# A graph layer and an Euler-step layer on eight cores: the spread of c_n as two wide products, and splits moved between ScalarE, GpSimd and VectorE

## The chip, the cores and the metric

The kernel runs on the 8 NeuronCores of one Trainium2 chip. Every core runs the same program on its own turn of the batches. The metric is the device time in microseconds of the slowest core; lower is better.

## The reference

`x` is 16 batches of 512 nodes by 128 features, `adj` a 512 by 512 sparse weighted adjacency matrix. Two layers follow each other, each with a residual and a layer norm:

```
A = adj + I;  deg = colsum(A) + rowsum(A) - diag(A);  dinv = rsqrt(deg)
A_hat = A * dinv[:, None] * dinv[None, :]
agg = A_hat @ x                                   # per batch
h   = relu(batchnorm(agg @ W1.T + b1))            # statistics over all batches and nodes
g   = batchnorm(h @ W2.T + b2)
x1  = layernorm(x + g)

h0  = x1 @ fc_in_w.T + fc_in_b
w_eff = w * clip(d, 0, 1) @ w.T;  alph = sigmoid(alpha_train)
8 times: h0 += 1/8 * (alph * 0.5 * (adj @ h0 - h0) + h0 @ w_eff - h0 + x1)
out = layernorm(x1 + h0)
```

## The kernel before

Nodes lie as T = 4 tiles of 128, hidden features as FH = 2 tiles of 128. Every core does the first layer for all B = 16 batches, since the batch norms need them, and the second for its own two (OWN = 2). The batches go in 8 pairs (PAIRS) where the norm's relu and the second weight are applied.

Most products are made in three passes. A float32 matrix is split into a high part in the rounded type F32R (`_hi`) and the remainder (`_lo`); `split_mm` (line 993 is its matmul) does high by high, high by low and low by high. ScalarE usually makes the high part (a copy), VectorE or GpSimd the low part (a subtraction). Where no split is at hand, a product runs on float32 operands directly (lines 1164 and 1173 in `project`, `W2_32` with `zT`).

The order on each engine is written out by hand, with semaphores between the engines. In order of time:

* **Start.** TensorE runs `wake_clock` products of zeros (512 columns) while data arrives. R's powers (`r_power`, `r_powers`, `r_low`) are powers of w_eff. `spread(bank[3], c_n_hi, c_n_lo, ...)` lays the per-node factor c_n out as a row over all partitions: eight products of 128 columns, each with its own stationary operand. Degrees come from transposes on TensorE (L1100) and sums on VectorE (L708) and ScalarE (L465, `colsum_ready`). GpSimd adds the identity to the diagonal blocks of A_T (L366, `eye_added`). Then VectorE copies X_hi[0] (L718), takes the reciprocal (L719), makes Ah_hi[0] (L721), X_lo[0] (L723), the four Ah_lo (L726), dinv's split (L729, L731) and X_lo[1] (L733).
* **Aggregation.** `aggregate_first` does batch 0 in the order in which operands come; `spread` of dinv follows it. Then for every batch b: `aggregate(b)` and `hidden(b - 1)`.
* **Square.** `p_square(u)` computes row tile u of P2, the square of the Euler step's matrix P, into bank u. It is also the filler of the waits around the batch norms. ScalarE makes `P2_hi[u]` and a float32 copy `P2_32[u]` (`p2_high`, `p2_store`), GpSimd makes `P2_lo[u]` (`p2_low`, L427). `p2_low(2)` and `p2_low(3)` stand behind `pool.wait_ge(x_scaled, 1)`.
* **Relu and second weight.** `relu(j, f, ...)` (L574) on ScalarE, splits of h on VectorE and ScalarE (`h_high`, L578), and `project(j)` on TensorE. In pairs 1 to 6 the first batch runs in float32 and the second split; in pairs 0 and 7 the f = 1 tile runs in float32 and f = 0 split.
* **x1.** `x_plus_y` (L876), statistics (L882, L887), `x_normalize` (L900) writes x1_32 with four VectorE instructions, `x1_high` (L618) is ScalarE's, `x1_low` (L907) VectorE's. TensorE transposes x1_32 (L1203), and x1T is split too (L622, L911) before it meets the G matrices (`two_levels`).
* **Steps.** Three rounds of `times_p2`, TensorE throughout.
* **End.** Per node tile: statistics, root on ScalarE (L659), factors, normalize. ScalarE normalizes tiles 0 to 2 (`y_normalize`, L654), VectorE tile 3 (L980). SyncE stores tiles 0 to 2 and half of tile 3, ScalarE's queue the other half.

Of the kernel before, what the change touches and what calls it, by code (L numbers as in the profile page):

```python
# [17 lines left out]
F32 = mybir.dt.float32  # L18
F32R = mybir.dt.float32r
# [26 lines left out]
def gnn_core(nc, x, adj_t, adj, vectors, weights, out):  # L46
# [12 lines left out]
    with ExitStack() as ctx:  # L59
# [3 lines left out]
        def at(name, kb, shape, dt=F32):  # L63
            return nc.alloc_sbuf_tensor_at(name, shape, dt, offset=base + int(kb * 1024))
# [105 lines left out]
        center = at("center", 85.5, [P, P], F32R)  # L170
        g_tmp = at("g_tmp", 87.5, [P, 2, STEPS, D])
# [20 lines left out]
        def sem(name):  # L192
            return ctx.enter_context(nc.semaphore(name))
# [17 lines left out]
            "al_ready", "c_ready", "c_row_mm", "c_row_ready"))  # L211
        Pn_scaled, PT_scaled, c_d_ready, eye_scaled = (sem(n) for n in (
# [4 lines left out]
        P2_mm, P2_stored, P2_ready = sem("P2_mm"), sem("P2_stored"), sem("P2_ready")  # L217

# [24 lines left out]
        y_mom, y_sd, y_norm, out_act, out_dve = (sem(n) for n in ("y_mom", "y_sd", "y_norm", "out_act", "out_dve"))  # L243
# [48 lines left out]
        def relu_count(j, f, to):  # L292

            before = 0 if j == 0 else 2 * j + 2
            return before + f + 1 + (FH * (to - 1) if j in (0, PAIRS - 1) else 0)
# [43 lines left out]
        def _(pool):  # L339
# [18 lines left out]
            for t in range(T):  # L358

                diag = A_T[:, t, t * P:(t + 1) * P]  # L360
                pool.wait_ge(colsum_ready, t + 1)
                if t < 2:
                    pool.wait_ge(A_sum_ready, 1)
                else:
                    pool.wait_ge(A_tr, t)
                pool.tensor_tensor(diag, diag, ident[:], ALU.add).then_inc(eye_added, 1)  # L366
# [59 lines left out]
            def p2_low(u):  # L426
                pool.tensor_tensor(P2_lo[:, u], P2_32[:, u], P2_hi[:, u].bitcast(F32), ALU.subtract).wait_op(  # L427
                    P2_stored, u + 1, GE).then_inc(P2_ready, 1)

            p2_low(0)  # L430
            p2_low(1)
            pool.wait_ge(x_scaled, 1)
            p2_low(2)
            p2_low(3)

        @block.scalar
        def _(act):
# [25 lines left out]
            for t in range(T):  # L463
                act.wait_ge(adj_t_in[t], 16)
                act.activation(sum_junk[:, t], A_T[:, t], ACT.Copy, accum_out=cs[:, t:t + 1]).then_inc(colsum_ready, 1)  # L465
            act.activation(sd, deg, ACT.Sqrt).wait_op(deg_ready, 1, GE).then_inc(sd_ready, 1)
# [59 lines left out]
            def p2_high(u):  # L526
                act.activation(P2_hi[:, u], bank[u], ACT.Copy).wait_op(P2_mm, u + 1, GE)
# [54 lines left out]
            for b in range(2):  # L582
                for f in range(FH):
                    relu(0, f, b, b + 1)
            for j in range(1, PAIRS):
                if j == PAIRS - 1:
                    act.wait_ge(z_stored, FH * B)
                    for b in range(2):
                        for f in range(FH):
                            relu(j, f, b, b + 1)  # L590
                    break
                for f in range(FH):
                    relu(j, f, 0, 2)
                if j == SLOTS - 1:

                    act.wait_ge(PT_ready, T)
                if j >= SLOTS:

                    act.wait_ge(o_done, 2 * (j - SLOTS + 1))
                if j in SPLIT_PAIRS:  # L600
                    h_high(j)

            p2_high(0)
            p2_store(0)
            act.activation(v2e, mv2[:, 1:2], ACT.Sqrt, bias=eps).wait_op(bn2_var, 1, GE).then_inc(bn2_sd, 1)
            act.activation(y_T[:, 1], o_bank(PAIRS - 1, 1), ACT.Identity, bias=t2, scale=s2).wait_op(
                bn2_ready, 1, GE).then_inc(yT_ready[1], 1)
            for u in (1, 2):
                p2_high(u)
                p2_store(u)  # L610
# [47 lines left out]
            for t in range(T):  # L658
                act.activation(rs_y[:, 0, t], mv_y[:, t, :, 1], ACT.Sqrt, bias=eps).wait_op(  # L659
                    y_mom, t + 1, GE).then_inc(y_sd, 1)  # L660
                if t:

                    for b in range(OWN):
                        last = y_normalize(t - 1, b)
                    last.then_inc(out_act, 1)
# [4 lines left out]
        def _(dve):  # L670
            links = [0]

            def linked(instruction):
# [14 lines left out]
                dve_link, n, GE).then_inc(c_ready, 1)  # L688

# [21 lines left out]
            for part in range(3):  # L711
# [5 lines left out]
            dve.wait_ge(*x_arrived(0))  # L717
            dve.tensor_copy(X_hi[:, 0], x_tile(0)).then_inc(X0_hi_ready, 1)  # L718
# [4 lines left out]
            dve.tensor_tensor(X_lo[:, 0], x_tile(0), X_hi[:, 0].bitcast(F32), ALU.subtract).wait_op(  # L723
                X0_hi_ready, 1, GE).then_inc(X0_split, 1)
            for t in range(T):
# [3 lines left out]
            n = linked(dve.tensor_copy(dinv_hi, dinv).wait_op(dinv_ready, 1, GE))  # L729

            dve.tensor_tensor(dinv_lo, dinv, dinv_hi.bitcast(F32), ALU.subtract).wait_op(  # L731
                dve_link, n, GE).then_inc(dinv_ready, 1)
            dve.tensor_tensor(X_lo[:, 1], x_tile(1), X_hi[:, 1].bitcast(F32), ALU.subtract).wait_op(  # L733
# [122 lines left out]
            for e in range(2):  # L856
                o_stats(PAIRS - 2, e)
            for e in range(2):
                o_stats(PAIRS - 1, e)
# [11 lines left out]
                bn2_ready, 1, GE).then_inc(yT_ready[0], 1)  # L871

# [59 lines left out]
            n = x_moments(1, range(0, 1))  # L932
            x1_low(0, 1)
            n += x_moments(1, range(1, T))
# [30 lines left out]
            for t in range(T):  # L965
# [11 lines left out]
                last.then_inc(y_mom, 1)  # L977
            inverse = y_inverse(T - 1)
# [6 lines left out]
        def _(pe):  # L985
# [39 lines left out]
            def aggregate_first():  # L1025
# [13 lines left out]
                product(0, False, X_hi, Ah_lo, Ah_ready, 1)  # L1039
                product(3, True, X_hi, Ah_hi, Ah_hi_ready, 3)  # L1040
# [66 lines left out]
            pe.wait_ge(c_ready, 1)  # L1107
            spread(bank[3], c_n_hi, c_n_lo, range(T)).then_inc(c_row_mm, 1)
            r_power(1)
            pe.wait_ge(A_sum_ready, 1)  # L1110
# [10 lines left out]
            pe.wait_ge(dinv_ready, 2)  # L1121
            spread(bank[5], dinv_hi, dinv_lo, range(T)).then_inc(dinv_row_mm, 1)
# [25 lines left out]
            def project(j):  # L1148
# [6 lines left out]
                for e in range(2):  # L1155
# [10 lines left out]
                    elif j in SPLIT_PAIRS:  # L1166
# [98 lines left out]
            pe.wait_ge(P2_ready, T)  # L1265
# [86 lines left out]
```

## Time and profile before

| what | value |
|---|---|
| median of 3 runs | 173.09 us (172.95 to 173.10) |
| profiled execution, its own time | 173.5 us |
| span of its slowest core (first to last instruction) | 172.0 us |
| spans of its eight cores | 170.3 to 172.0 us |
| TensorE busy | 162.2 us, 94% |
| VectorE busy | 115.1 us, 67% |
| ScalarE busy | 105.7 us, 61% |
| GpSimd busy | 64.3 us, 37% |

The profiled execution's time is 1.5 us more than the span of its slowest core: what lies ahead of the first instruction and behind the last. In the rows, PE is TensorE, PEld its weight loads, DVE VectorE, ACT ScalarE, POOL GpSimd, SPq and ACTq the DMA issues of SyncE and ScalarE. L993 is line 993 of the kernel. Times are in us from the start of the span, mean durations in ns.

### The profile page before, as it was taken

The numbers are of one execution on the slowest core, as the hardware profiler recorded it, in microseconds if no ns is written. First come the engines' busy times: TensorE is split into PE (matmuls) and PEld (weight loads), VectorE is DVE, ScalarE is ACT, GpSimd is POOL, SyncE is SP. The second block draws the span as 40 slices with busy tenths as digits, with TensorE's granted clock in tenths as the row PEclk, the third lists the DMA queues.
The fourth block names the chain that finished last, engine by engine and source line by source line (L and its number), as shares of the span: only waits on it lengthen the run. The fifth ranks groups of instructions, "written<-read, shape, count | busy, mean of one in ns | idle before, by whom it ended". The sixth has DMA issues, their size and how long they took to land.

```text
span 172.0 us, 2458 instructions; the slowest of 8 cores (170.3 to 172.0 us)
## 1 busy us (share of the span) xinstructions
PE 162.2 (94%) x804; PEld 131.2 (76%) x804; DVE 115.1 (67%) x244; ACT 105.7 (61%) x227; POOL 64.3 (37%) x68
## 2 busy tenths in 40 slices
PE   4999999999999999999999999999989999999980
PEld 3876788788888888888666655668669889999980
DVE  2379889799777787668966999958994123211263
ACT  5538459989968888766489999907842123201142
POOL 6150229988888888795500000143410000000000
PEclk9999999999999999999999999999999999999999
DMA  6669522222124100000000000000000000000003
GB/s 101 218 155 306 168 67 63 61 61 61 61 65 136 49 0 2 0 4 0 0 0 0 0 0 0 6 0 0 0 0 0 4 0 0 0 4 0 0 11 111
DMA packets 4043, 7.36 MB, mean 43 GB/s; under 512 B 448, under 2 KB 1216, under 8 KB 3904
## 3 DMA queue, kind: packets, MB, share of 16 engines
q1 hardware_dynamic: 3888, 7.15, 15.2%
q8 instruction: 6, 0.10, 0.2%
q10 hardware_dynamic: 144, 0.07, 0.1%
q14 instruction: 5, 0.04, 0.1%
HBM read 6.69 MB, written 0.52 MB: 42 GB/s over the span
## 4 chain that ended last, share of the span: by engine, by line
PE 80%; DVE 12%; DMA 3%; ACT 2%; issue 1%; SPq 0%; DVEq 0%; ACTq 0%
PE banks L993 66%; PE banks L1164 6%; DMA A_T<-adj_t 3%; PE banks L1173 2%; PE banks L1100 2%; DVE Ah_lo L726 2%; DVE x L900 1%; DVE x_lo L907 1%; PE banks L1067 1%; DVE st_y L971 1%; DVE st_x L882 1%; ACT zT L574 1%; DVE small L807 1%; PE banks L1209 1%; PE banks L1211 1%
## 5 line engine op out<-in xcount | busy, mean ns | idle before, releaser
L993 PE MATMUL banks<-Ah_hi,X_hi 128*128 128x512 f32 x60 | 23.6, 394 | 0.0
L993 PE MATMUL banks<-Ah_lo,X_hi 128*128 128x512 f32 x60 | 23.4, 390 | 0.0
L993 PE MATMUL banks<-Ah_hi,X_lo 128*128 128x512 f32 x60 | 23.4, 390 | 0.0
L574 ACT ACTIVATE zT<-zT,small 128x1024 f32<-128x1024 f32 (+1 forms) x20 | 19.9, 1056 | 0.4 <-DVE small L817 0.4
L369 POOL TENSOR_TENSOR X_lo<-X_ring,X_hi 128x512 fp32r<-128x512 f32 x12 | 16.0, 1335 | 10.4 <-ACT X_hi L446 10.4
L766 DVE TENSOR_TENSOR ag_lo<-ag,ag_hi 128x512 fp32r<-128x512 f32 x15 | 17.3, 1153 | 3.7 <-ACT ag_hi L480 2.6
L770 DVE BATCH_NORM_STATS2 st<-zT 128x6 f32<-128x512 f32 x28 | 19.0, 681 | 0.0
L487 ACT ACTIVATE zT<-banks 128x512 f32<-128x512 f32 x32 | 17.4, 588 | 2.5 <-DVE st L780 2.4
L480 ACT ACTIVATE ag_hi<-ag 128x512 fp32r<-128x512 f32 x15 | 9.5, 633 | 12.6 <-DVE ag L762 12.6
L762 DVE TENSOR_TENSOR ag<-banks,dinv_row 128x512 f32<-128x512 f32 x16 | 11.0, 688 | 8.9 <-PE banks L993 8.9
L949 DVE TENSOR_TENSOR V_lo<-banks,V_hi 128x256 fp32r<-128x256 f32 x12 | 4.7, 423 | 15.6 <-ACT V_hi L647 15.6
L647 ACT ACTIVATE V_hi<-banks 128x256 fp32r<-128x256 f32 x12 | 4.4, 383 | 16.1 <-PE banks L993 16.1
L993 PE MATMUL banks<-V_hi,P_hi 128*128 128x256 f32 x48 | 13.6, 283 | 0.0
L993 PE MATMUL banks<-V_hi,P_lo 128*128 128x256 f32 x48 | 13.6, 283 | 0.0
L993 PE MATMUL banks<-V_lo,P_hi 128*128 128x256 f32 x48 | 13.6, 283 | 0.0
L993 PEld LDWEIGHTS banks<-Ah_hi,X_hi 128*128 128x128 f32 x60 | 11.3, 188 | 2.6 <-POOL X_lo L369 0.2
L993 PEld LDWEIGHTS banks<-Ah_lo,X_hi 128*128 128x128 f32 x60 | 11.3, 188 | 2.4
L993 PEld LDWEIGHTS banks<-Ah_hi,X_lo 128*128 128x128 f32 x60 | 11.3, 188 | 2.1
L391 POOL TENSOR_TENSOR G<-G,g_tmp 128x384 f32<-128x384 f32 (+3 forms) x15 | 12.7, 869 | 0.3
L823 DVE BATCH_NORM_STATS2 st<-banks 128x6 f32<-128x512 f32 x16 | 11.1, 693 | 1.7 <-PE banks L993 1.7
L993 PE MATMUL banks<-ag_lo,W_hi 128*128 128x512 f32 x30 | 11.8, 393 | 0.0
L993 PE MATMUL banks<-ag_hi,W_hi 128*128 128x512 f32 x30 | 11.8, 393 | 0.0
(222 smaller groups left out, 432.8 us busy)
## 6 DMA issues: line engine op xcount, KB each, us to landing
X_ring<-x SPq DMA_DIRECT2D x14, 256.0 KB, 2.9
A_T<-adj_t SPq DMA_DIRECT2D x4, 256.0 KB, 5.6
A_n<-adj SPq DMA_DIRECT2D x1, 1024.0 KB, 8.9
X_own<-x SPq DMA_DIRECT2D x2, 256.0 KB, 4.1
out<-y_out SPq DMA_DIRECT2D x3, 128.0 KB, 1.8
raw<-weights SPq DMA_DIRECT2D x1, 320.0 KB, 4.7
vec<-vectors SPq DMA_DIRECT2D x1, 73.5 KB, 2.0
out<-y_out ACTq DMA_DIRECT2D x1, 64.0 KB, 1.8
```

The costliest lines, as they stand in the source:

```text
L369: pool.tensor_tensor(X_lo[:, b % 2], x_tile(b), X_hi[:, b % 2].bitcast(F32), ALU.subtract).wait_op(X_hi_ready, b, GE).then_inc(X_split, 1)
L391: added = pool.tensor_tensor(G_32[:, slots], G_32[:, slots], g_tmp[:, m % 2, slots], ALU.add)
L480: act.activation(ag_hi[:, b % 2], ag_32[:, b % 2], ACT.Copy).wait_op(ag32_ready, b + 1, GE).then_inc(ag_hi_ready, 1)
L487: act.activation(zT[:, f, b], z_bank(b, f), ACT.Copy).wait_op(z_done, FH * b + f + 1, GE).then_inc(z_stored, 1)
L574: act.activation(z, z, ACT.Relu, bias=t1[:, f:f + 1], scale=s1[:, f:f + 1]).then_inc(h_ready, 1)
L762: dve.tensor_tensor(ag_32[:, b % 2], bank[b % 2], dinv_row[:], ALU.mult).wait_op(agg_done, b + 1, GE).then_inc(ag32_ready, 1)
L766: dve.tensor_tensor(ag_lo[:, b % 2], ag_32[:, b % 2], ag_hi[:, b % 2].bitcast(F32), ALU.subtract).wait_op(ag_hi_ready, b + 1, GE).then_inc ...
L770: return dve.bn_stats(st1[:, f, b], zT[:, f, b]).wait_op(z_stored, FH * b + f + 1, GE)
L823: dve.bn_stats(st2[:, 2 * j + e], o_bank(j, e)).wait_op(o_done, 2 * j + e + 1, GE).then_inc(o_read, 1)
L949: dve.tensor_tensor(V_lo[:, i % 2, t], v_cols(i, t).rearrange("p (b d) -> p b d", d=D), V_hi[:, i % 2, t].bitcast(F32), ALU.subtract).wait_op(
L993: done = pe.matmul(dst, w, m, start=begin, stop=end, skip_group_check=shared)
L1164: last = pe.matmul(o_bank(j, e), W2_32[:, f], zT[:, f, 2 * j], start=f == 0, stop=f == FH - 1).wait_op(h_ready, relu_count(j, f, 2), GE)
```

## The change

* The spread of c_n: VectorE multiplies the identity, repeated four times, by c_n_hi and by c_n_lo (`c_eye`), and TensorE sums each over the partitions with one 512-column product against ones. One more wake product follows `r_power(1)`.
* X_hi[0] is copied by ScalarE ahead of its root of deg, X_lo[0] is made by GpSimd ahead of its last diagonal. dinv's split stands among the Ah_lo, and its spread goes into the middle of `aggregate_first`.
* The first pair's relus run f = 1 before f = 0. The last pair's second batch is split in both tiles, for which ScalarE adds one `h_high` and VectorE one low part.
* P2_lo[1] is made by VectorE straight from bank 1, without `p2_store(1)`. GpSimd does tiles 0, 2 and 3, no longer behind `x_scaled`. TensorE waits for P2's tiles one by one in `p2_times_x(0)`. VectorE's second x1_low of batch 0 stands ahead of the next batch's statistics.
* At the end VectorE normalizes one half of tile 2, in ScalarE's place.

```diff
+            def c_diagonal(part, values):
+
+                dve.tensor_tensor(c_eye[:, part], ident[:].rearrange("p (t n) -> p t n", t=1).broadcast_to([P, T, P]),
+                                  values.bitcast(F32).rearrange("p (t n) -> p t n", n=1).broadcast_to([P, T, P]),
+                                  ALU.mult).wait_op(c_ready, 1, GE).then_inc(c_eye_ready, 1)
+
+            c_diagonal(0, c_n_hi)
+            c_diagonal(1, c_n_lo)
...
-            pe.wait_ge(c_ready, 1)
-            spread(bank[3], c_n_hi, c_n_lo, range(T)).then_inc(c_row_mm, 1)
+            for part in range(2):
+                last = pe.matmul(bank[3], ones[:], c_eye[:, part].rearrange("p t n -> p (t n)"), start=part == 0,
+                                 stop=part == 1).wait_op(c_eye_ready, part + 1, GE)
+            last.then_inc(c_row_mm, 1)
             r_power(1)
+            wake_clock(1)
...
+                if t == T - 1:
+                    pool.tensor_tensor(X_lo[:, 0], x_tile(0), X_hi[:, 0].bitcast(F32), ALU.subtract).wait_op(
+                        X0_hi_ready, 1, GE).then_inc(X0_split, 1)
                 pool.tensor_tensor(diag, diag, ident[:], ALU.add).then_inc(eye_added, 1)
...
+            act.activation(X_hi[:, 0], x_tile(0), ACT.Copy).wait_op(*x_arrived(0), GE).then_inc(X0_hi_ready, 1)
             act.activation(sd, deg, ACT.Sqrt).wait_op(deg_ready, 1, GE).then_inc(sd_ready, 1)
...
-            dve.wait_ge(*x_arrived(0))
-            dve.tensor_copy(X_hi[:, 0], x_tile(0)).then_inc(X0_hi_ready, 1)
...
-            dve.tensor_tensor(X_lo[:, 0], x_tile(0), X_hi[:, 0].bitcast(F32), ALU.subtract).wait_op(
-                X0_hi_ready, 1, GE).then_inc(X0_split, 1)
...
+            ah_low(0)
+            n = linked(dve.tensor_copy(dinv_hi, dinv))
+            ah_low(1)
             dve.tensor_tensor(dinv_lo, dinv, dinv_hi.bitcast(F32), ALU.subtract).wait_op(
                 dve_link, n, GE).then_inc(dinv_ready, 1)
+            for t in range(2, T):
+                ah_low(t)
...
                 product(0, False, X_hi, Ah_lo, Ah_ready, 1)
+
+                pe.wait_ge(dinv_ready, 2)
+                spread(bank[5], dinv_hi, dinv_lo, range(T)).then_inc(dinv_row_mm, 1)
...
-                for f in range(FH):
+                for f in reversed(range(FH)):
                     relu(0, f, b, b + 1)
...
+                    act.wait_ge(o_done, 2 * (j - SLOTS + 1))
+                    h_high(j)
                     break
...
+            dve.tensor_tensor(h_lo[(PAIRS - 1) % SLOTS][:, 2], zT[:, 1, B - 1],
+                              h_hi[(PAIRS - 1) % SLOTS][:, 2].bitcast(F32), ALU.subtract).wait_op(
+                                  h_hi1, PAIRS - 1, GE).then_inc(h_lo1, 1)
...
-                    elif j in SPLIT_PAIRS:
+                    elif e and j:
...
-            p2_low(0)
-            p2_low(1)
-            pool.wait_ge(x_scaled, 1)
-            p2_low(2)
-            p2_low(3)
+            p2_low(0, 1)
+            p2_low(2, 2)
+            p2_low(3, 3)
...
+            p2_high(1).then_inc(P2_1_hi_ready, 1)
...
+            dve.tensor_tensor(P2_lo[:, 1], bank[1], P2_hi[:, 1].bitcast(F32), ALU.subtract).wait_op(
+                P2_1_hi_ready, 1, GE).then_inc(P2_1_ready, 1)
...
             x1_low(0, 0)
-            n = x_moments(1, range(0, 1))
             x1_low(0, 1)
-            n += x_moments(1, range(1, T))
+            n = x_moments(1, range(T))
...
+                    if b == 0:
+                        pe.wait_ge(*((P2_1_ready, 1) if t == 1 else (P2_ready, max(t, 1))))
...
-            pe.wait_ge(P2_ready, T)
...
-                    for b in range(OWN):
+                    if t == T - 1:
+
+                        act.wait_ge(out_half, 1)
+                    for b in range(OWN - (t == T - 1)):
                         last = y_normalize(t - 1, b)
...
+            dve.tensor_scalar(y_out[:, T - 2, 1], y_cols(T - 2, 1), mv_y[:, T - 2, 1, 0:1], rs_y[:, 1, T - 2, 1:2],
+                              ALU.subtract, ALU.mult).wait_op(y_norm, T - 1, GE).then_inc(out_half, 1)
```

## Rows read from the trace of the kernel before

**Rows 1.** Cores: span and mean granted TensorE clock

```profile
core 0: 172.0 us, clock 0.999
core 1: 171.6 us, clock 0.993
core 2: 170.8 us, clock 0.998
```

**Rows 2.** The page, part 4: the chain that ended last, by engine

```profile
PE 80%; DVE 12%; DMA 3%; ACT 2%; issue 1%; SPq 0%; DVEq 0%; ACTq 0%
```

**Rows 3.** The chain in order of time, core 0: start, us, what

```profile
13.07 0.60 DVE X_lo L723
...
121.17 2.04 DVE x L900 x4
```

**Rows 4.** Timeline of core 0, first TensorE work: start, us, what, out<-in, count

```profile
2.57 2.47 PE L1023 MATMUL banks<-wake,ones 128*128 128x512 f32 x5 [2.57 <-POOL small L346]
...
7.51 0.41 PE L993 MATMUL banks<-R_lo,R_hi 128*128 128x128 f32 x1
...
7.72 0.41 PE L993 MATMUL banks<-R_hi,R_lo 128*128 128x128 f32 x1
```

**Rows 5.** Timeline of core 5, the same product

```profile
7.24 0.28 PE L993 MATMUL banks<-R_lo,R_hi 128*128 128x128 f32 x1
```

**Rows 6.** Timeline of core 0, 11 to 22 us, in order of time

```profile
11.29 0.46 POOL L366 TENSOR_TENSOR A_T<-A_T,ident 128x128 f32<-128x128 f32 x1 [0.40 <-PE banks L1100]
...
12.13 0.21 ACT L466 ACTIVATE small<-small 128x4 f32<-128x4 f32 x1 [2.56 <-DVE small L714]
...
12.58 0.49 DVE L721 TENSOR_SCALAR Ah_hi<-A_T,small 128x512 fp32r<-128x512 f32 x1
...
19.14 0.68 DVE L762 TENSOR_TENSOR ag<-banks,dinv_row 128x512 f32<-128x512 f32 x1
...
21.09 1.29 POOL L369 TENSOR_TENSOR X_lo<-X_ring,X_hi 128x512 fp32r<-128x512 f32 x1 [2.29 <-ACT X_hi L446]
...
21.63 0.76 DVE L748 SCALAR_TENSOR_TENSOR small<-vec,small 128x1 f32<-128x1 f32 x1
```

**Rows 7.** Timelines of core 0's ScalarE and TensorE around the first relus

```profile
87.46 5.20 ACT L574 ACTIVATE zT<-zT,small 128x512 f32<-128x512 f32 x6 [0.40 <-DVE small L817]
...
93.22 2.36 ACT L574 ACTIVATE zT<-zT,small 128x1024 f32<-128x1024 f32 x2
...
88.31 0.39 PE L993 MATMUL banks<-PT_hi,Pn_lo 128*128 128x512 f32 x1
...
89.03 1.13 PE L1173 MATMUL banks<-zT,W 128*128 128x512 f32 x2 [0.33 <-ACT zT L574]
```

**Rows 8.** The chain of core 0 in the last pair

```profile
112.55 0.69 PE banks L993 x3
...
113.24 0.86 PE banks L1173 x2
```

**Rows 9.** x1, core 0: two lines' durations (ns min/median/max), then the timeline

```profile
L900 DVE TENSOR_SCALAR x<-xy,small,rs_x x8: 335/342/1350, 121.1 to 128.4; 128x128 f32<-128x128 f32 x8
...
L907 DVE TENSOR_TENSOR x_lo<-x,x_hi x4: 409/418/1474, 123.5 to 129.6; 128x256 fp32r<-128x256 f32 x4
...
121.32 1.30 POOL L427 TENSOR_TENSOR P_lo<-P,P_hi 128x512 fp32r<-128x512 f32 x1 [1.02 <-DVE rs_x L894]
...
123.90 1.29 POOL L427 TENSOR_TENSOR P_lo<-P,P_hi 128x512 fp32r<-128x512 f32 x1 [1.28 <-ACT P L530]
...
124.03 0.60 ACT L622 ACTIVATE x1T_hi<-banks 128x512 fp32r<-128x512 f32 x1 [0.21 <-PE banks L1203]
...
126.80 0.36 PE L993 MATMUL banks<-G_hi,x1T_hi 128*128 128x256 f32 x1 [0.54 <-DVE x1T_lo L911]
```

**Rows 10.** Timeline of core 0, the end

```profile
168.81 0.73 DVE L980 TENSOR_SCALAR y_out<-banks,mv_y,rs_y 128x128 f32<-128x128 f32 x2
...
169.76 0.39 SPq L335 DMA_DIRECT2D out<-y_out  x1
```

More of the change, by code:

```diff
@@ L170, in gnn_core @@
         center = at("center", 85.5, [P, P], F32R)
+        c_eye = at("c_eye", 87.5, [P, 2, T, P], F32R)
         g_tmp = at("g_tmp", 87.5, [P, 2, STEPS, D])
@@ L211, in gnn_core @@
             "al_ready", "c_ready", "c_row_mm", "c_row_ready"))
+        c_eye_ready = sem("c_eye_ready")
         Pn_scaled, PT_scaled, c_d_ready, eye_scaled = (sem(n) for n in (
@@ L217, in gnn_core @@
         P2_mm, P2_stored, P2_ready = sem("P2_mm"), sem("P2_stored"), sem("P2_ready")
+        P2_1_hi_ready, P2_1_ready = sem("P2_1_hi_ready"), sem("P2_1_ready")
         wTd_ready, R_mm, R_hi_ready, R_ready, f_32_ready, f_hi_ready, f_ready = (sem(n) for n in (
@@ L242, in gnn_core @@
         V_mm, V_hi_ready, V_split = sem("V_mm"), sem("V_hi_ready"), sem("V_split")
-        y_mom, y_sd, y_norm, out_act, out_dve = (sem(n) for n in ("y_mom", "y_sd", "y_norm", "out_act", "out_dve"))
+        y_mom, y_sd, y_norm, out_act, out_dve, out_half = (sem(n) for n in (
+            "y_mom", "y_sd", "y_norm", "out_act", "out_dve", "out_half"))
         block = ctx.enter_context(nc.Block())
@@ L294, in relu_count @@
             before = 0 if j == 0 else 2 * j + 2
+            if j == 0:
+                return FH - f + FH * (to - 1)
             return before + f + 1 + (FH * (to - 1) if j in (0, PAIRS - 1) else 0)
@@ L424, in _, with p2_low @@
                                    h_hi0, PAIRS + 2, GE).then_inc(h_lo0_last, 1)
-            def p2_low(u):
+            def p2_low(u, stored):
                 pool.tensor_tensor(P2_lo[:, u], P2_32[:, u], P2_hi[:, u].bitcast(F32), ALU.subtract).wait_op(
-                    P2_stored, u + 1, GE).then_inc(P2_ready, 1)
-            p2_low(0)
-            p2_low(1)
-            pool.wait_ge(x_scaled, 1)
-            p2_low(2)
-            p2_low(3)
+                    P2_stored, stored, GE).then_inc(P2_ready, 1)
+            p2_low(0, 1)
+            p2_low(2, 2)
+            p2_low(3, 3)
         @block.scalar
@@ L526, in p2_high @@
             def p2_high(u):
-                act.activation(P2_hi[:, u], bank[u], ACT.Copy).wait_op(P2_mm, u + 1, GE)
+                return act.activation(P2_hi[:, u], bank[u], ACT.Copy).wait_op(P2_mm, u + 1, GE)
             def p2_store(u):
@@ L607, in _ @@
                 bn2_ready, 1, GE).then_inc(yT_ready[1], 1)
-            for u in (1, 2):
-                p2_high(u)
-                p2_store(u)
+            p2_high(2)
+            p2_store(2)
             def x_root(b):
@@ L722, in _, with ah_low @@
                 dinv_ready, 1, GE).then_inc(Ah0_hi_ready, 1)
-            dve.tensor_tensor(X_lo[:, 0], x_tile(0), X_hi[:, 0].bitcast(F32), ALU.subtract).wait_op(
-                X0_hi_ready, 1, GE).then_inc(X0_split, 1)
-            for t in range(T):
+            def ah_low(t):
                 dve.scalar_tensor_tensor(out=Ah_lo[:, t], in0=A_T[:, t], scalar=dinv[:, t:t + 1],
@@ L728, in _ @@
                                              *(Ah_hi_ready, t) if t else (Ah0_hi_ready, 1), GE).then_inc(Ah_ready, 1)
-            n = linked(dve.tensor_copy(dinv_hi, dinv).wait_op(dinv_ready, 1, GE))
+            ah_low(0)
+            n = linked(dve.tensor_copy(dinv_hi, dinv))
+            ah_low(1)
             dve.tensor_tensor(dinv_lo, dinv, dinv_hi.bitcast(F32), ALU.subtract).wait_op(
                 dve_link, n, GE).then_inc(dinv_ready, 1)
+            for t in range(2, T):
+                ah_low(t)
             dve.tensor_tensor(X_lo[:, 1], x_tile(1), X_hi[:, 1].bitcast(F32), ALU.subtract).wait_op(
@@ L1120, in _ @@
             aggregate_first()
-            pe.wait_ge(dinv_ready, 2)
-            spread(bank[5], dinv_hi, dinv_lo, range(T)).then_inc(dinv_row_mm, 1)
             for b in range(1, B):
```

## The prediction

> **What bounds the kernel now.** Read the cores first: the slowest, core 0, spans 172.0 us, core 2 170.8 [rows 1]. Then the page's chain that ended last: TensorE is 80% of it, VectorE 12% [rows 2]. The bound is a TensorE stream that never thins out; what a change can gain lies in the stretches where that stream is late, waits, or does more than it must. The chain in order of time names them: the start, VectorE work ahead of the first aggregation, the first relus, and three VectorE pieces after 121 us [rows 3]. From 126.80 to 163.94 TensorE is the chain, so whatever makes it reach 126.80 sooner is kept.
>
> The start differs between cores. On core 0 a 128-column product with its own weight load took 0.41 us, and the next began 0.21 later (7.51, 7.72) [rows 4]; the same product on core 5 took 0.28 [rows 5] and the next came after 0.12. The page's granted clock reads full there, so the level shows in the durations alone: core 0 is at 1.2 GHz, core 5 already at 2.4. Core 0's products come 0.11 apart only from about 11.3 us on. Before the difference all cores streamed the same five 512-column wake products [rows 4], then 128-column ones. Three of the eight cores (0, 1, 4) rose late; they are the three that span over 171 us. Core 2, which rose early although its rows of adj_t landed late too, spans 170.8 [rows 1].
>
> **The change, part by part.**
>
> *(a) c_n's spread.* Eight 128-column products at 0.21 us (1.7 us on a cold core) become two of 512 columns; five wakes took 2.47 with their drain, so under 0.49 each, 0.43 when stepped [rows 4]: 0.86 us. Their operands are two VectorE multiplies of 128x512, by the nearest row (two inputs in SBUF, not held up) 0.69 each, from 3.98 to 5.36; VectorE stands idle there until R's first power, which begins after that, so they are hidden. Without that cover they would cost up to 1.38. TensorE then reaches R's next power about 0.65 earlier and fills the rest with one wake, done at about 7.75, before the transposes of A_sum, which began at 8.35 for data that landed late. Nothing is gained directly: bounds 0 and 0.1, taken 0. The indirect effect is the clock. The stretch 5.6 to 7.9 changes from half weight loads to mostly 512-column products. If that brings every core up early, the slowest core becomes one like core 2: 172.0 - 170.8 = 1.2 us. If one core still comes late, most of it is lost, as the time is the slowest core's; but fewer late cores make it less likely that the late clock and late data fall on one core, as on core 0: core 1, late clock with earlier data, spans 171.6 [rows 1]. I take 0.2 of the 0.4. Nothing in the trace of before prices the new mix, so ends 0 and 1.2 stay.
>
> *(b) X0's split.* ScalarE stood idle for 2.56 us, from its last sum at 9.57 to its root at 12.13 [rows 6], and x0 was issued ahead of that, so its 0.62 us copy is hidden. VectorE loses the 0.42 us copy, which was under ScalarE's root anyway (0), and X_lo (0.60 in the chain [rows 3]). Two small dinv instructions move forward among the four Ah_lo (about 0.15 each) and are only moved. TensorE's own work from 13.12: twelve products at 0.23 plus the eight spread ones at 0.11 make 3.65, so aggregation 1 could begin at 16.8 instead of 17.66. But hidden(0) waits for VectorE's scale of ag, 19.14 [rows 6], behind a full VectorE queue, so only VectorE's own saving counts: about 0.5. Against it: GpSimd now does X_lo, 1.29 us by its like [rows 6], ahead of its last diagonal. That begins at 11.29 [rows 6], so it holds GpSimd to 12.58 and, with the diagonal's 0.46, to 13.0. VectorE's Ah_hi[0] is due at 12.58 [rows 6]. GpSimd work does stop VectorE in this trace: a 128x1 instruction took 0.76 at 21.63, ending with GpSimd's X_lo (21.09 to 22.38) [rows 6]. So 0.35 to 0.75 comes back. Net: +0.5 to -0.3, I take +0.15. ScalarE's Ah_hi[3], due at 13.95, still finds its diagonal ready.
>
> The Trainium skill, page "SBUF — State Buffer", section "SBUF: two separate sides", says that VectorE (in a two-port mode or with two SBUF inputs) and GpSimd take one shared port pair as an exclusive lock for a whole instruction. It speaks against this part: by it Ah_hi[0] waits for GpSimd and the part is worth 0.15 or less, without it 0.5; the 0.76 row agrees with it.
>
> *(c) First pair's relus in the order f=1, f=0.* Four relus of 512 take (5.20 - 2.36) / 4 = 0.71 each (2.36 being two of 1024) [rows 7]. TensorE's first product reads f=1. It now waits until 89.03, 0.49 after its last product of the square is done (88.31 + 0.23) [rows 7]; after, f=1 is ready at 88.2 and it goes on at once. The split passes need f=0, VectorE's cast (0.43) and low part (0.69), which come 0.71 later than now: the third pass stalls 0.23. Gain 0.49 - 0.23 = 0.26; bounds 0 and 0.5. In the pairs behind, ScalarE needs 2.93 us a pair and TensorE 3.10, so the lead stays.
>
> *(d) Last pair's second tile split.* Two full-precision products (0.86) become three passes (0.69) [rows 8]: -0.17. ScalarE's extra copy (0.63) follows its last relu at 110.77 and delays only P2's copies; VectorE's extra 0.69 lies between statistics that wait on TensorE.
>
> *(e) Square's low parts.* This is the largest term. VectorE's x normalize takes 2.04 in the chain [rows 3], for four instructions whose median is 0.342 but one of which took 1.35 [rows 9]: GpSimd's P2_lo[2], made to wait for x_scaled, ran from 121.32 to 122.62 under it. The second x_lo took 1.47 against 0.41, ending after GpSimd's P2_lo[3] (123.90 to 125.19) [rows 9]. After, GpSimd has no P2_lo[1] to do; P2_lo[2] starts when ScalarE has stored it, which one copy fewer puts at about the old place of P2_lo[1] (119.0), so it ends near 120.6 in the old time, ahead of the normalize at 121.09; and the x_lo pair runs together, before 123.9. So 1.01 and 1.06 fall away, but other things come next: x_hi (ScalarE) is done at 122.87; ScalarE's P2 store and then x1T_hi, which began at 124.03 [rows 9], can begin at 123.83 and be done at 124.43; x1T_lo adds 0.67: 125.15. TensorE itself needs until 125.05. It began there at 126.80 [rows 9]: gain 1.65. VectorE's new P2_lo[1] (0.68) stands in the 0.59 gap ahead of x plus y (117.98 to 118.57) and costs 0.1 there. Net 1.55; bounds 0.5 (P2_lo[2] still under the normalize) and 1.7. The per-tile waits for P2 in front of its use find all tiles ready (GpSimd done at 125.2, use at 126.5).
>
> *(f) End.* VectorE's extra normalize (0.41 by its like [rows 10]) fits into the 0.35 in which it waits for ScalarE's last root, costing 0.03. ScalarE's last normalize goes, so SyncE's third store no longer holds up its last (169.76) [rows 10]; the other last store, on ScalarE's queue from 169.62, then ends it. Gain 0.1 to 0.2, taken 0.14.
>
> **Sum.** b 0.15 + c 0.26 + d 0.17 + e 1.55 + f 0.14 = 2.27; with a 0.2 it is 2.47. The profiled execution took 173.5 us (172.0 of it span): it gives 171.0. The median of the runs is 173.09, 0.4 lower, with the same chain, so the forecast is 173.09 - 2.47 = 170.6.
>
> **Rivals.** (1) *Every core's clock rises early*: 1.2 instead of 0.2, so 169.6. For it: the new products are as dense as the wakes that preceded every early rise. Against: the wait for A_sum (about 7.75 to 8.3) opens a new hole on cores whose data lands late. Chance 0.30. (2) *GpSimd's P2_lo[2] still collides with VectorE's normalize*, as ScalarE stores it only 0.2 to 0.4 us early enough: e is 0.5, the time 171.6. Chance 0.15. (3) *Slower*: shortening the stretch to 7.75 makes a core miss the later rise at 11.3 too, and it enters the aggregation at 1.2 GHz. A product then costs up to 0.49 - 0.23 = 0.26 more; ten products at the low level undo the 2.5 gained, 24 (two batches) cost 6.2 and give about 177. Against: that core's wait and its wakes are as before from 8.3 on. Chance 0.05. (4) *It does not do what it says*: the holds of (e) move to other VectorE work (x1T_lo, ScalarE), so under 0.35 us is left in all: 173.0. Chance 0.05. The forecast has 0.45.
>
> **How the numbers follow.** A tenth each way is cut: below, the early clock with (b) and (e) at their good ends (2.27 + 1.2 + 0.35 + 0.15, 169.1) is cut to 169.3; above, rival 2 is taken in, 171.6. The range is 169.3 to 171.6. A measurement of this kernel cannot tell less than 0.2% (0.35 us) from nothing. Faster: 0.45 + 0.30 + 0.15 = 0.90; same 0.05; slower 0.05.
>
> **What would show it.** (a) in all cores' first products, whether every core's 128-column pair stands 0.11 apart by 8 us; cores' spans within 0.5 of each other if so. (b) Ah_hi[0] longer than 0.49, or late behind GpSimd; aggregation 1 about 4.0 instead of 4.5 after the first product. (c) no hole between the square and the first f32 product. (d) three passes in the last pair. (e) all normalize instructions at 0.34 and x_lo at 0.41, and 7.1 us from TensorE's y transposes (118.12 now) to its first G product (126.80 now), where 8.7 lie. (f) last stores issued together. It is wrong above all if the lock of GpSimd over VectorE only changes place in (e), or if the clock's rise is decided by something else than the products of that stretch.

## The result, and the profile after

The changed kernel takes 169.89 us (median of 5 runs, 169.87 to 169.92) against 173.09 (172.95 to 173.47, 5 runs beside them) for the kernel before: ratio 0.9812, 95% interval 0.98 to 0.9823. That is 3.20 us less, where 2.47 were forecast; the time lies in the range and 0.7 below the forecast. In one execution in each of two later series of the kernel before, the cores of one die showed a granted clock of 0.83 to 0.85 and the time was over 190 us; the medians below leave these two out.

First the page of the kernel after (span, busy engines, chain by engine), then its cores (span, mean granted TensorE clock):

```profile
span 168.3 us, 2455 instructions; the slowest of 8 cores (167.8 to 168.3 us)
...
PE 159.8 (95%) x800; PEld 129.3 (77%) x800; DVE 115.2 (68%) x247; ACT 106.4 (63%) x227; POOL 64.9 (39%) x68
...
PE 88%; DVE 8%; ACT 1%; issue 1%; POOL 1%; DVEq 0%; POOLq 0%
```

```profile
core 1: 168.3 us, clock 1.000
core 2: 168.2 us, clock 0.992
```

TensorE's share of the chain went from 80% to 88%, VectorE's from 12% to 8% [rows 2]: work that stood on VectorE left the path. The spans of the eight cores now lie within 0.5 us of each other; before they spread over more than 1.2 [rows 1]. Cores that rose early gained 2.5 (170.8 to 168.3 or 168.2 for core 2 and its like), the slowest gained 3.7. So one part of the gain is the same on every core, another exists only where a core used to be late.

Cutting the slowest core's execution at the same instructions shows where (start times read in each trace, core 0 before, core 1 after; each stretch agrees on all eight cores to 0.07, but for the first two and the last):

| stretch | before | after | gain | part |
|---|---|---|---|---|
| start to the reciprocal of deg's root | 12.37 | 11.20 | 1.17 | a, and when data landed |
| to the first product of hidden(0) | 8.17 | 7.76 | 0.41 | b |
| to z's full-precision products | 62.15 | 62.16 | 0 | |
| to pair 1's first full-precision product | 10.23 | 10.10 | 0.13 | c |
| to the transposes of y | 25.20 | 25.02 | 0.18 | d |
| to the first product with G | 8.68 | 7.05 | 1.63 | e |
| to the first statistics of y | 37.16 | 37.15 | 0 | |
| to the end of the span | 7.99 | 7.86 | 0.13 | f |

Only part of the first row is the clock. A_sum's transposes began at 8.35 before and at 7.99 after, and core 0 before had waited 0.22 for A_sum, whose data landed late. From the start of these transposes to the reciprocal lie 4.01 to 4.02 on the three late cores before, and 3.04 to 3.05 on the five others: a late core pays 0.97 for its clock, and what is more than that comes from when its data landed.

The start, core 1 after (start, us, what; `x4` is a group of four):

```profile
5.69 1.05 PE L1141 MATMUL banks<-c_eye,ones 128*128 128x512 f32 x2
...
6.94 0.41 PE L1023 MATMUL banks<-R_lo,R_hi 128*128 128x128 f32 x1
...
7.37 0.73 PE L1053 MATMUL banks<-wake,ones 128*128 128x512 f32 x1
...
7.99 0.79 PE L1133 MATMUL banks<-ident,A_sum 128*128 128x128 f32 x4
...
8.62 1.04 PE L1133 MATMUL banks<-ident,A_T 128*128 128x128 f32 x8
```

This core is still at 1.2 GHz in R's power (0.41 for a 128-column product, as in [rows 4]) but at 2.4 in the transposes of A_T: eight in 1.04. On core 0 before, the same eight took 1.91. All eight cores have risen by the end of the A_sum transposes. Then the reciprocal, and part b around it:

```profile
10.13 1.27 POOL L373 TENSOR_TENSOR X_lo<-X_ring,X_hi 128x512 fp32r<-128x512 f32 x1
...
11.20 0.18 DVE L739 RECIPROCAL small<-small 128x4 f32<-128x4 f32 x1 [0.27 <-ACT small L474]
...
11.36 0.46 POOL L375 TENSOR_TENSOR A_T<-A_T,ident 128x128 f32<-128x128 f32 x1
...
11.42 0.68 DVE L741 TENSOR_SCALAR Ah_hi<-A_T,small 128x512 fp32r<-128x512 f32 x1
```

GpSimd makes X_lo where its last diagonal stood before (it starts 1.07 ahead of the reciprocal, the diagonal started 1.08 ahead [rows 6]), and the diagonal behind it. X_lo is done at 11.40, and only the diagonal lies under VectorE's Ah_hi[0], which took 0.68 in place of 0.49 [rows 6]. The first relus, core 1:

```profile
86.97 1.02 PE L1207 MATMUL banks<-zT,W 128*128 128x512 f32 x2
...
87.44 0.43 DVE L851 CAST h_hi<-zT 128x512 fp32r<-128x512 f32 x1 [1.65 <-ACT zT L582]
...
87.89 0.69 DVE L852 TENSOR_TENSOR h_lo<-zT,h_hi 128x512 fp32r<-128x512 f32 x1
...
87.92 0.50 PE L1023 MATMUL banks<-h_hi,W_hi 128*128 128x512 f32 x1
...
88.25 0.40 PE L1023 MATMUL banks<-h_hi,W_lo 128*128 128x512 f32 x1
...
88.64 0.50 PE L1023 MATMUL banks<-h_lo,W_hi 128*128 128x512 f32 x1
```

The hole of [rows 7] is gone: the full-precision product follows the square. In its place the first split pass waits for VectorE's cast, done at 87.87, and the third pass for its low part, done at 88.58. In the last pair the chain of core 1 (start, us, what) goes from a full-precision pair straight into 24 split passes, where before another full-precision pair stood behind three passes [rows 8]:

```profile
109.98 0.86 PE banks L1207 x2
110.84 5.48 PE banks L1023 x24
116.32 0.99 PE banks L1222 x8
```

The stretch around x1, core 1, to be set against [rows 9]:

```profile
117.52 1.30 POOL L436 TENSOR_TENSOR P_lo<-P,P_hi 128x512 fp32r<-128x512 f32 x1 [4.87 <-ACT P L538]
...
119.21 1.11 DVE L929 TENSOR_SCALAR x<-xy,small,rs_x 128x128 f32<-128x128 f32 x4
...
120.57 0.86 DVE L936 TENSOR_TENSOR x_lo<-x,x_hi 128x256 fp32r<-128x256 f32 x2
...
121.83 0.58 ACT L632 ACTIVATE x1T_hi<-banks 128x512 fp32r<-128x512 f32 x1
...
122.01 1.29 POOL L436 TENSOR_TENSOR P_lo<-P,P_hi 128x512 fp32r<-128x512 f32 x1 [3.19 <-ACT P L538]
...
122.45 0.69 DVE L940 TENSOR_TENSOR x1T_lo<-banks,x1T_hi 128x512 fp32r<-128x512 f32 x1 [0.24 <-ACT x1T_hi L632]
...
123.29 0.36 PE L1023 MATMUL banks<-G_hi,x1T_hi 128*128 128x256 f32 x1
```

GpSimd is done at 118.82, ahead of the normalize, and starts again at 122.01, behind both x_lo. The four normalizes take 1.11 where they took 2.04 in the chain [rows 3], the two x_lo 0.86. TensorE no longer waits for x1T_lo ahead of G.

The end, core 1: the last two stores are issued 0.03 apart, on two queues, right behind the last normalizes [rows 10]:

```profile
165.29 0.73 DVE L1010 TENSOR_SCALAR y_out<-banks,mv_y,rs_y 128x128 f32<-128x128 f32 x2
...
166.07 0.38 SPq L341 DMA_DIRECT2D out<-y_out  x1
166.10 0.37 ACTq L680 DMA_DIRECT2D out<-y_out  x1
```

### The profile page after: what moved, and what is told of

Its sections match the earlier page's. It is cut to its first block, busy times and chain, and to the rows that moved or that the text cites. A ratio compares the mean times of both kernels' runs of the same rounds, so it can differ in the third digit from the quotient of the medians.

```text
span 168.3 us, 2455 instructions; the slowest of 8 cores (167.8 to 168.3 us)
## 1 busy us (share of the span) xinstructions
PE 159.8 (95%) x800; PEld 129.3 (77%) x800; DVE 115.2 (68%) x247; ACT 106.4 (63%) x227; POOL 64.9 (39%) x68
## 4 chain that ended last, share of the span: by engine, by line
PE 88%; DVE 8%; ACT 1%; issue 1%; POOL 1%; DVEq 0%; POOLq 0%
PE banks L1023 71%; PE banks L1198 6%; PE banks L1053 2%; PE banks L1207 2%; DVE Ah_lo L745 1%; PE banks L1243 1%; PE banks L1245 1%; PE banks L1249 1%; PE banks L1100 1%; DVE st_y L999 1%; DVE small L730 1%; PE banks L1222 1%; ACT rs_y L669 1%; PE banks L1237 1%; PE banks L1141 1%
## 5 line engine op out<-in xcount | busy, mean ns | idle before, releaser
L431 POOL TENSOR_TENSOR h_lo<-zT,h_hi 128x512 fp32r<-128x512 f32 x1 | 1.3, 1274 | 27.3 <-DVE h_hi L878 27.3
```

## Experiments

Each kernel was timed beside the kernel before on the same chip, whose median there was 173.24 for the first four, 173.30 and 173.42 for the two series of the others. The first four ran on another chip than the others. "Late core" below is one that is still at 1.2 GHz in the transposes of A_T (1.91 for eight, not 1.04). A core of a kernel with parts b to f spans 169.0 or more if it is late, and 167.5 to 168.9 if not, but for one whose data came very late (below).

**Part a, taken apart.** Four kernels, timed together. The first is the changed kernel with the old spread and no added wake:

```diff
-            for part in range(2):
-                last = pe.matmul(bank[3], ones[:], c_eye[:, part]..., start=part == 0, stop=part == 1)...
-            last.then_inc(c_row_mm, 1)
+            pe.wait_ge(c_ready, 1)
+            spread(bank[3], c_n_hi, c_n_lo, range(T)).then_inc(c_row_mm, 1)
             r_power(1)
-            wake_clock(1)
```

> The changed kernel with c_n's spread as eight 128-column products again and without the extra wake product (part a undone, all else kept). Theory (the early clock on all cores comes from part a): some cores stand at 0.21 us between 128-column products until about 11.3 us again, the slowest spans about 1 us more, the time is 170.6 to 170.9. Rival (the cores' late clock was chance of those executions, or comes from another part): the time stays at 169.9 and all cores are at 0.11 by 8 us.

Measured: 170.82 (169.79 to 171.35), ratio 0.9847 (0.9808 to 0.9886). Its four executions have slowest cores of 168.2, 169.3, 169.2 and 169.7: three of four with a core at 169.0 or more, none in the five of the changed kernel. The profiled one is the good one, no core late in it. So a kernel without a can have all cores early, and the expected time came without the expected picture in the profile.

The second keeps the wide products and drops the wake:

```diff
             r_power(1)
-            wake_clock(1)
```

> The changed kernel without the extra wake product behind r_power(1); the two wide products stay. If the width of the products alone brings the clock: 169.9 and all cores at 0.11 by 8 us. If the filled time up to the transposes matters: one or more cores late, 170.5 to 170.9. I hold the second for a little likelier (0.55).

Measured: 170.91 (170.56 to 171.39), ratio 0.9861 (0.9835 to 0.9887); all four executions have a core at 169.0 or more. Core 7 of the profiled one, late:

```profile
7.16 0.41 PE L1023 MATMUL banks<-R_hi,R_lo 128*128 128x128 f32 x1
8.34 1.09 PE L1133 MATMUL banks<-ident,A_sum 128*128 128x128 f32 x4 [0.76 <-DVE A_sum L725]
9.22 1.92 PE L1133 MATMUL banks<-ident,A_T 128*128 128x128 f32 x8
```

TensorE stands idle from 7.57 to 8.34, entered that hole at the low level, and leaves it there. Its reciprocal comes at 12.35.

The third keeps the wake and has the old spread (first diff without its last line):

> The changed kernel with the eight 128-column products, and the extra wake product kept behind r_power(1). If the wake alone brings the clock: 169.9. If the narrow products are what kept it low: 170.5 to 171.0, with the wake pushing the transposes back by up to 0.3 us on cores that are late anyway.

Measured: 171.27 (171.25 to 171.41), ratio 0.9882 (0.9863 to 0.9901), the slowest of the three by its median, though the three intervals overlap; five of eight cores late. Core 1:

```profile
7.94 0.73 PE L1042 MATMUL banks<-wake,ones 128*128 128x512 f32 x1
8.47 1.05 PE L1122 MATMUL banks<-ident,A_sum 128*128 128x128 f32 x4
9.32 1.91 PE L1122 MATMUL banks<-ident,A_T 128*128 128x128 f32 x8
```

Behind the 128-column products the wake ends so late that it pushes the transposes to 8.47. TensorE has hardly a hole here and still is not at the high level at 9.32. Either half alone is thus no better than no a at all. The two together in the changed kernel were timed only on the other chip, where the kernel before, too, had a core at 171.5 or more in all 13 of its executions; on this chip the next kernel has the two together.

The fourth is the kernel before with part a alone:

> The kernel before with part a alone: VectorE's two diagonal products, the two wide products and the extra wake. Theory: only the slowest cores gain, the eight spans close up to within 0.6 us and the time is 172.2 to 172.5. Rival (part a works only together with the lighter start of part b): 173.0.

Measured: 172.78 (172.2 to 174.0, 8 runs), ratio 0.9985 (0.9956 to 1.0014), not to be told from the kernel before by its interval, and slower than the 172.2 to 172.5 expected. The slowest core spans 171.5 or more in 3 of its 8 executions, and in all 11 of the kernel before beside it. In the profiled execution no core is late, all span 170.0 to 170.6, and every stretch behind the reciprocal is as before. That is what a does: nothing to a core that rose early (170.8 before for core 2), some 1.0 less for one that would have been late, where it works.

**The changed kernel again**, twice, with nothing edited:

> The changed kernel itself again, as the control for the kernels of this call. If all cores get the clock early in every execution: 169.8 to 170.0 and every core's span under 168.5. If that was luck of five executions: a core at 169 or more now and then, median up to 170.9.

> The changed kernel once more, as the control for the two wakes on the same chip. By its nine executions so far: 169.9 to 170.4, one execution in nine with a core over 169.

Measured: 170.35 (169.99 to 170.93), ratio 0.9826 (0.9792 to 0.986), and 170.20 (169.99 to 170.88), ratio 0.983 (0.9804 to 0.9855). One execution of four and one of five have a core at 169.3. That the first five executions were all of the good kind was partly luck: a makes late cores rarer and does not end them. Counting this kernel's three series and two kernels below that start as it does and are within 0.15 us of it behind (the relus' order and the filler), 6 of 22 executions have a core at 169.0 or more, against 11 of 12 for the three with a part of a undone. The 12 come from one chip and at least 17 of the 22 from another, so this comparison alone does not part a from the chip; 3 of 8 against 11 of 11 above, on one chip, does. Of 72 cores in the nine profiled executions with all of a and one wake, 7 are late.

**Two wakes**, beside the second repeat (`wake_clock(2)` behind `r_power(1)`):

> The changed kernel with two wake products behind r_power(1) in place of one, to fill TensorE's wait for A_sum on cores that are still at 0.21 us by then. If the filled time decides: no core over 168.6 in any execution, median 169.9 to 170.1, less scatter than the changed kernel beside it. If it does not help, or the second wake pushes the transposes back on slow-clocked cores: cores at 169 and more as often, 170.2 to 170.6.

Measured: 170.64 (169.97 to 170.81), ratio 0.9834 (0.9811 to 0.9857); no late core in the profile, a core at 169.0 or more in three of five executions. No gain over one wake can be seen.

**Part e: the wait back.** GpSimd's `pool.wait_ge(x_scaled, 1)` is put back ahead of P2_lo[2], so that it runs under the normalize again:

```diff
             p2_low(0, 1)
+            pool.wait_ge(x_scaled, 1)
             p2_low(2, 2)
```

> The changed kernel with one line back: GpSimd waits for x_scaled before P2_lo[2]. Theory (the gain of the x1 stretch is VectorE no longer held by GpSimd): one of the four normalize instructions takes about 1.35 us, the first G product comes about 1.0 later, time +1.0 (170.9). Rival (the gain comes from the work taken off ScalarE and GpSimd, which keeps): the same as the changed kernel.

Measured: 171.58 (170.41 to 172.09), ratio 0.9885 (0.9835 to 0.9934). A core of the profiled execution is late, so the stretch is the measure: y's transposes to G 7.60 on all cores, 0.55 more. Core 0:

```profile
118.83 2.11 DVE L930 TENSOR_SCALAR x<-xy,small,rs_x 128x128 f32<-128x128 f32 x4
...
119.06 1.29 POOL L436 TENSOR_TENSOR P_lo<-P,P_hi 128x512 fp32r<-128x512 f32 x1 [6.82 <-DVE rs_x L924]
...
121.09 0.63 PE L1238 MATMUL banks<-ident,x 128*128 128x128 f32 x4 [0.40 <-DVE x L930]
```

The hold is back whole, 2.11 in place of 1.11, but TensorE waits only 0.40 for x: in the other 0.45 it had products of P and x1 to do. VectorE is held for 1.00 and the end moves by 0.55, where 1.0 was expected.

**The order of x_lo and X_lo[0] back**, one execution: the second `x1_low` behind the first statistics as before, and X_lo[0] made by VectorE behind Ah_hi[0].

```diff
+            n = x_moments(1, range(0, 1))
             x1_low(0, 1)
-            n = x_moments(1, range(T))
+            n += x_moments(1, range(1, T))
...
-                if t == T - 1:
-                    pool.tensor_tensor(X_lo[:, 0], ...)
...
+            dve.tensor_tensor(X_lo[:, 0], ...)
```

> The changed kernel with two undos that lie in different stretches and are read from the trace apart. (1) The statistics of the next batch between the two x_lo again: with the normalize free, the second x_lo comes at about 121.2, before GpSimd's P2_lo[3] (122.0), so from TensorE's y transposes to its first G product 7.05 us stay (theory), against 8.0 if the order alone carried the gain. (2) X_lo[0] back on VectorE: from the reciprocal to hidden(0)'s first product 8.2 us, as before the change, against 7.6 to 8.0 now; if GpSimd's hold on Ah_hi[0] had eaten the whole saving it would be no longer than now.

Measured: 171.59, three cores at 169.4 or more. The stretch to G is 7.05, as without the edit: the order alone is worth nothing, since x_lo's second begins at 122.71 on core 0, ahead of GpSimd's next low part at 123.64. The stretch from the reciprocal to hidden(0) is 8.04 on all eight cores (8.2 was expected), where the changed kernel has 7.57 to 7.92 (and 7.64 to 8.23 in its two repeats): X_lo on GpSimd is worth 0.27 at the first profile's middle of 7.77, and gains least on the cores where GpSimd holds VectorE longest.

This execution also shows best what a late row of adj_t does. Core 7, timeline, then by microsecond `us`, the busy time of PE, PEld, DVE, ACT and POOL (with their instructions), PEclk, DMA share and GB/s:

```profile
7.06 0.44 PE L1053 MATMUL banks<-wake,ones 128*128 128x512 f32 x1
8.61 0.91 PE L1133 MATMUL banks<-ident,A_sum 128*128 128x128 f32 x4 [1.10 <-DVE A_sum L722]
9.31 1.91 PE L1133 MATMUL banks<-ident,A_T 128*128 128x128 f32 x8
```

```profile
7.00:8.00 1.00, 0.50 (x3) 0.19 (x2) 0.23 (x1) 0.24 (x1) 0.00 (x0) 1.00 0.80 211
8.00:9.00 1.00, 0.39 (x3) 0.42 (x4) 0.86 (x3) 1.00 (x4) 0.06 (x1) 0.91 0.44 170
9.00:10.00 1.00, 1.00 (x7) 1.00 (x6) 0.45 (x1) 1.00 (x5) 1.00 (x3) 0.50 0.16 61
```

The core had risen; it waited 1.10 for A_sum and fell back (granted clock 0.91, then 0.50) until 12 us. Its span is 169.8. Core 5 of the same execution had risen by its wake, waited until 8.96, did not fall, and spans 169.4 for the late data alone.

**Wait and order back together**, one execution (the two edits of part e above, X_lo[0] left on GpSimd):

> The changed kernel with both GpSimd's wait for x_scaled and the statistics between the two x_lo back; only P2_lo[1]'s move stays of part e. Theory: the two holds chain. The late normalize pushes the second x_lo behind the start of P2_lo[3], and the stretch from the y transposes to the first G product is 8.5 to 8.7 us, 1.5 more than with either undone alone would add up to (0.55 + 0). Rival (the holds are independent): 7.6.

Measured: 172.8. The stretch to G is 8.68 on all cores, exactly that of the kernel before, with P2_lo[1] still on VectorE and `p2_store(1)` still gone. Core 7:

```profile
120.73 1.29 POOL L436 TENSOR_TENSOR P_lo<-P,P_hi 128x512 fp32r<-128x512 f32 x1 [6.79 <-DVE rs_x L924]
...
123.30 1.30 POOL L436 TENSOR_TENSOR P_lo<-P,P_hi 128x512 fp32r<-128x512 f32 x1 [1.28 <-ACT P L539]
...
123.41 1.47 DVE L937 TENSOR_TENSOR x_lo<-x,x_hi 128x256 fp32r<-128x256 f32 x1
...
126.21 0.36 PE L1025 MATMUL banks<-G_hi,x1T_hi 128*128 128x256 f32 x1 [0.54 <-DVE x1T_lo L941]
```

The holds chain: the first alone costs 0.55, the second place alone 0, both 1.63, because GpSimd's late start at 120.73 is what brings its next low part to 123.30 and so under x_lo. All of e's gain lies in these two, none measurable in P2_lo[1]'s move by itself. Whether the two edits would gain as much with P2_lo[1] still on GpSimd, where it would stand ahead of P2_lo[2], was not run.

**Part c: the relus' order back** (`for f in range(FH)`, and `relu_count` to match):

> The changed kernel with the first pair's relus in the old order f=0, f=1. By the traces of the two kernels the new order gives 0.12 us between the end of the last z products and the second pair, not the 0.26 predicted: so +0.1 (170.0). If the predicted size were right: +0.26 (170.15).

Measured: 170.28 (170.17 to 171.12), ratio 0.9835 (0.9793 to 0.9877), beside 170.35 of the changed kernel: not to be told apart by the time. By the stretches the two halves are 6.34 and 3.90 (after: 5.85 and 4.25), so the order is worth 0.14.

**A filler into the waits of c.** Three products of the square (tile 2 of P's second) are moved from behind the first pair to between its full-precision product and its split passes:

```diff
+                        if j == 0 and e == 0:
+                            p_square(1, range(2, T - 1))
...
                 project(j)
-                if j == 0:
-                    p_square(1, range(2, T - 1))
```

> The changed kernel with the three products of the square that followed the first pair put between the first batch's full-precision product and its split passes, where TensorE waits 0.45 us for VectorE's cast and low part in the changed kernel. Theory: the wait is covered, the second pair starts 0.45 us earlier, time -0.4 (169.5). Rival: ScalarE's relus of the second pair become the bound (the f=1 relu of pair 1 ends about 91.1, TensorE would want it at 91.35): -0.1 to -0.3.

Measured: 170.97 (170.21 to 171.28), ratio 0.9853 (0.9816 to 0.9889), with a core at 169.0 or more in three of its four executions. Core 1, the relus, the last filler and the first split pass:

```profile
85.89 5.20 ACT L582 ACTIVATE zT<-zT,small 128x512 f32<-128x512 f32 x6 [0.40 <-DVE small L840]
...
88.30 0.39 PE L1023 MATMUL banks<-PT_hi,Pn_lo 128*128 128x512 f32 x1
88.53 0.40 PE L1023 MATMUL banks<-h_hi,W_hi 128*128 128x512 f32 x1
```

All waits are filled and pair 1 begins 0.45 earlier after the first (3.80 for 4.25); but the stretch behind it grows from 25.04 to 25.40, for ScalarE's six relus take the same 5.20 and pair 2 waits for the next ones: its first product starts 3.39 behind pair 1's, where 3.10 lay. Net 0.08, where 0.4 was expected. ScalarE's pace covers what c still leaves: filling it ends hardly sooner. The rest of the difference in time is late cores.

## Why the prediction was right, and where its sizes were off

The sum of its own steps without the clock was 2.27; the stretches give 0.41 + 0.13 + 0.18 + 1.63 + 0.13 = 2.5, which is also what early cores show (170.8 to 168.3). That the chain is TensorE's, that e is the largest term, and which waits fall away in it, all held.

* **(a), taken as 0.2 between 0 and 1.2: mis-sized, and the time came nearest to rival 1.** Rival 1 gave 169.6 and the time is 169.89. Of the 1.2 that it read off rows 1, 0.97 is the clock and the rest is when data landed. Against the medians a is worth 3.20 - 2.5 = 0.7, for the profiled execution of before was itself 0.4 slower than its median: rival 1 subtracted the 1.2 that was read against 172.0 from a median with 0.4 less in it, so its 169.6 was 0.3 too low. In the two repeats the same difference is 0.5 and 0.7. The direct gain, 0, was right (e4_spread_alone, early cores). The sign asked for, products 0.11 apart by 8 us, was missed by cores 1 and 2, which rose only in the transposes of A_sum. The reason to go no higher than 0.2 was that one late core is enough. That is so, and it is what the repeats show; but it was given too much weight, as in 16 of 22 executions with a no core is at 169.0 or more. The objection made to rival 1, a new hole where data lands late, exists too (core 7 above), and that the first five executions show no late core was partly luck.
* **(b), 0.15 between -0.3 and 0.5: measured 0.41**, 0.25 to 0.60 over the cores, but -0.06 on one core of a repeat. GpSimd's work came where it was expected, up to 0.6 behind the reciprocal. What failed is the price of the hold: 0.35 to 0.75 was forecast and 0.19 came, against a saving of 0.60 for which 0.5 was taken. The price counted VectorE as stopped at least until GpSimd's recorded end. A late core with X_lo and the diagonal exactly in the forecast places (core 1 of e3_old_spread_wake):

```profile
11.38 1.28 POOL L371 TENSOR_TENSOR X_lo<-X_ring,X_hi 128x512 fp32r<-128x512 f32 x1 [0.40 <-PE banks L1122]
12.61 0.45 POOL L373 TENSOR_TENSOR A_T<-A_T,ident 128x128 f32<-128x128 f32 x1
...
12.67 0.68 DVE L730 TENSOR_SCALAR Ah_hi<-A_T,small 128x512 fp32r<-128x512 f32 x1
```

Ah_hi[0] needs 0.49 by itself and ends 0.28 behind GpSimd (13.35 and 13.07), so it was let in about 0.2 ahead of the recorded end. On all cores of all profiled executions with X_lo on GpSimd where it took 0.5 or more, it ends 0.28 or 0.29 behind X_lo or the diagonal. How long it is held thus follows from when that instruction ends: on core 7 of the second repeat X_lo was still running until 11.77, Ah_hi[0], begun at 10.98, took 1.07, and the stretch took 8.23, longer than before. The Trainium skill, page "SBUF — State Buffer", section "SBUF: two separate sides", says that the one that starts first has the shared ports for its whole instruction and the other is blocked. The trace agrees that the second is stopped outright and not slowed, up to those last 0.2.
* **(c), 0.26: measured 0.13 to 0.14.** The first hole closed as said, 0.49 (6.34 to 5.85). The mis-sized step is the stall that comes back, forecast at 0.23 for the third pass alone: pair 1 starts 4.25 behind the first full-precision product where it started 3.90 behind it, which is 0.35. The filler kernel has the same products without a wait in 3.80. So the waits for the cast and for the low part cost 0.45 now, and the old order had lost 0.10 at this place.
* **(d), 0.17: measured 0.17 to 0.18.** The chain from that full-precision pair to y's transposes took 6.51 before and 6.34 after.
* **(e), 1.55 between 0.5 and 1.7: measured 1.63.** The sign asked for was 7.1 in place of 8.7: 7.05 and 8.68. P2_lo[2] ended 0.39 ahead of the normalize (forecast 0.5), x1T_hi begins 5.59 behind y's transposes (forecast 5.71, before 5.91). The two holds were priced at 1.01 and 1.06 and the sum cut by TensorE's own work; the experiments agree with the total and show that neither hold can be priced alone. The loss of 0.1 to VectorE's P2_lo[1] is not seen.
* **(f), 0.14: measured 0.14.** The last store is issued 5.66 behind y's first statistics on every core, where it was 5.80 to 5.82; the end of the slowest core's span gained 0.13. The two stores are issued 0.03 apart.
* **Rivals.** Rival 2 (GpSimd still under the normalize) was priced at 171.6. Its collision was made in e5_wait_back: 0.55, which on the forecast's own sum makes 171.15. Its price took the whole hold as lost. Rival 3, a core that misses the later rise too, was seen in no run: late cores are at the high level in the first aggregation, and their stretch to hidden(0) is 7.76 to 7.78 like that of others. Rival 4 fell.

Left open: what decides, on a core that enters the wait for A_sum at the high level, whether it falls back (core 7 of e6_xlo_and_x0_back did after 1.10 and core 3 of e10_wait_and_order_back after 0.76, core 5 of the former did not after 1.01), and whether the cores at 169.0 to 169.3 in executions without a profile were late by the clock or by the data. Whether part a on the kernel before makes late cores rarer than its 3 of 8 executions show was not tried further.

## What to carry to other kernels

Where a program ends with its slowest core, count the executions and cores that are late, not only the mean of one profile: an edit at the start that does nothing for most cores was worth some 0.5 to 0.7 us here by making the worst one rarer. Price a hold of VectorE by GpSimd at the end of the stretch and not at the instruction: 1.00 of hold cost 0.55 alone, and 1.63 when it brought a second one. A wait that is cheap to fill may be covered by another engine's pace; look one stretch further before counting it.

## What the runs showed of the hardware

* **The clock of eight cores rises at different times in one program, after the same instructions.** At 9.3 us three of eight were still at 1.2 GHz in the kernel before; with the old spread in the changed kernel it was five of eight with the wake behind it and none without, in one execution each. A 128-column product with its own weights stands 0.21 us behind the last at that level and 0.11 at the other; a 512-column one 0.43 to 0.49 and 0.23.
* **A core can lose the level again at once**: after 1.10 us of waiting core 7 above went from 1.00 to 0.50 and stayed there for some 3 us, although its products followed each other without a hole.
* **GpSimd stops VectorE outright and lets go near its own end.** Ah_hi[0] ended 0.28 to 0.29 behind GpSimd's instruction whether it had been held for 0.06 or for 0.58.
* **A hold works both ways.** With the wait back, GpSimd's second low part ran while VectorE was in x_lo and took 1.46 in place of 1.29:

```profile
121.19 0.75 DVE L937 TENSOR_TENSOR x_lo<-x,x_hi 128x256 fp32r<-128x256 f32 x2
...
121.64 1.46 POOL L436 TENSOR_TENSOR P_lo<-P,P_hi 128x512 fp32r<-128x512 f32 x1 [1.29 <-ACT P L539]
```

* **A VectorE subtraction with one operand in PSUM was not held** under GpSimd: x1T_lo, from 122.45, took 0.69 under GpSimd's 122.01 to 123.30.
